# A gated cross-attention and FFN kernel: scalars loaded later, the down projection's tail in pairs on two partition halves, the last output in two column halves

## Chip, cores and metric

The kernel runs on one core of a Trainium2 chip. The metric is the device time of one execution in microseconds (us), the median of several runs.

## The reference

For each of 8 rows of the batch (256 tokens of 1024 numbers), with a context of the same shape as key and value:

```
S[c, d] = dot(ctx[c], layernorm(x)[d]) / 16          # 256 x 256
x = x + tanh(g_xattn) * softmax(S, over c) @ ctx
h = layernorm(x)
gate = fp8(h / s_g) @ gate_w.T * scales        # gate_w: 2752 x 1024
up   = fp8(h / s_u) @ up_w.T * scales          # up_w:   2752 x 1024
hidden = silu(gate) * up
x = x + tanh(g_ffn) * (fp8(hidden / s_d) @ down_w.T * scales)    # down_w: 1024 x 2752
```

fp8() rounds to the 8-bit format and clips at 448. The two gates, three weight scales and three input scales are eight scalars.

## The kernel before

All weights stay in SBUF as bf16: `w_gate` and `w_up` in 11 pairs of 256 inner features, `w_down` in 22 blocks (`KI`) of 128 inner features. 2752 is 21 x 128 + 64, so the last block, number 21, has only `DTAIL` = 64 real rows. The kernel zeroes its other 64 rows of `w_down` (line 304) and multiplies it like the rest.

Each engine has its own instruction list, written out by hand; semaphores (`s_...`) tie them together, and each engine works strictly in the order of its list. A row of the batch goes like this on TensorE (`row`, line 641): for each of 11 pairs p the gate products (`product(b, p, 0)`, into `ps_gate[p % 2]`) and the up products (into `ps_up[p % 2]`), with the next row's attention set in between them; then the down stage. The gate and up tails (pair 10) already run as pairs of matmuls on two column halves of the array (lines 578 and 580), the gate tail into partitions 0 to 63 of its bank, the up tail into partitions 64 to 127 of the other.

ScalarE takes SiLU of the gate bank (`silu`), VectorE multiplies by up (`hidden_product`), and rounds to 8 bits in passes over the pair: exponent, range, add, subtract, clip (`hidden_exponent` ... `hidden_clip`, lines 829 to 858). The result is `hq`, which has the inner features on partitions and 256 tokens along the row. Each pass counts up to `s_hq`.

The down stage computes four groups g = (token tile t, column half h), each 128 tokens by 512 columns, each summed over 22 blocks in a PSUM bank of its own: `ps_down0`, `ps_down1`, `ps_misc0`, `ps_misc1`. In rows 1 to 7 groups 0 and 1 run together, block by block, then group 2, then group 3 (`down`). In row 0 all four run block by block (`down_row0`), since the down weights are still arriving, in 7 pieces: blocks 0 to 5, 6 to 11, then two blocks each, and block 20 with the 64 rows of block 21. VectorE adds each finished group to x (`residual2`, lines 887 to 892), and SyncE stores it; in the last row group by group (`store_half`).

The opening overlaps row 0's attention, row 1's attention and the loading of weights. SyncE's queue loads row 0's x and context, row 1's x, then row 1's transposed x and context into a part of `w_down` that is free until then. ScalarE's queue loads the eight scalars first; ScalarE waits for them, takes the two tanh, and goes on to copy row 0's transposed context out of PSUM (`context_rows`). GpSimd issues the weight loads, which begin when the second tile of row 1's x has landed. TensorE transposes x, the context and the mean of row 0 itself (`turn_x`, `turn_context`, `turn_mean`). `factors` (line 692) on VectorE makes the scale factors of the scalars.

Of the kernel before, what the change touches and what calls it, by code (L numbers as in the profile page):

```python
# [40 lines left out]
def gated_xattn_ffn(nc, x, x_t, ctx, ctx_t, scalars, gate_main, gate_tail, up_main, up_tail,  # L41
# [5 lines left out]
    with es:  # L47
# [80 lines left out]
        s_pad = sem("padding_zeroed")  # L128
# [83 lines left out]
        def _(sp):  # L212
# [34 lines left out]
            for t in range(TT):  # L247
                load_x(1, t, s_x_first[1][t])
            load_xt(1, xT_row1, s_xt_row1)
# [3 lines left out]
            sp.wait_ge(s_wd[last_piece], 32)  # L253
# [32 lines left out]
            for g in range(NG):  # L286
                store_half(BATCH - 1, g)
            for t in range(TT):
                sp.wait_ge(s_store[t], 16 * (BATCH - 1 + HALVES))

        @block.gpsimd
        def _(pool):
# [11 lines left out]
            pool.memset(w_down[DTAIL:P, KI - 1, :], 0.0).then_inc(s_pad, 1)  # L304
            pool.wait_ge(s_pad, 1)
# [32 lines left out]
            pool.dma_start(w_down[0:DTAIL, KI - 1, :], down_tail).then_inc(s_wd[last_piece], 16)  # L338
# [7 lines left out]
        def _(act):  # L346
            act.dma_start(sc[:, :], scalars.to_broadcast([P, 8])).then_inc(s_scal, 16)
            act.wait_ge(s_scal, 16)
            act.activation(fac[:, 0:2], sc[:, 0:2], ACT.Tanh).then_inc(s_tanh, 1)

# [49 lines left out]
            for t in range(TT):  # L400
                context_rows(t)
            exps(0, 0)
# [41 lines left out]
        def _(pe):  # L444
# [139 lines left out]
            def down_step(b, g, k):  # L584
                t, h = divmod(g, HALVES)
                m = pe.matmul(down_bank(b, g)[:, :], hq[:, k, t * P:(t + 1) * P],  # L586
                              w_down[:, k, h * 512:(h + 1) * 512], start=(k == 0), stop=(k == KI - 1))
                if k == KI - 1:
                    m.then_inc(s_down, 1)

            def down_row0():
                pe.wait_ge(s_x1, 2 * NG)
                for k in range(KI):
                    if k % 2 == 0:
                        pe.wait_ge(s_hq, k // 2 + 1)
                    if k in piece_from:
                        i = piece_from.index(k)
                        pe.wait_ge(s_wd[i], 32 if i == last_piece else 16)
                    for g in range(NG):
                        down_step(0, g, k)  # L600
# [5 lines left out]
                    if k == 17:  # L606
                        q_transposes(1, 3)

            def down(b, groups):
                if 0 in groups:  # L610
                    pe.wait_ge(s_out, NG * b)
                for k in range(KI):
                    if 0 in groups and k % 2 == 0:
                        pe.wait_ge(s_hq, PAIRS * b + k // 2 + 1)
                    for g in groups:
                        down_step(b, g, k)
# [6 lines left out]
            turn_mean(0)  # L623
# [6 lines left out]
            pe.wait_ge(s_pad, 1)  # L630
# [10 lines left out]
            def row(b, following):  # L641
# [29 lines left out]
        def _(dve):  # L671
# [139 lines left out]

            def hidden_product(b, p):
# [6 lines left out]
                else:  # L819
# [4 lines left out]
                    v = act_sb[0:DTAIL, p % 2, SEQ:2 * SEQ]  # L824
                    dve.scalar_tensor_tensor(out=v, in0=ps_up[p % 2][DTAIL:2 * DTAIL, SEQ:2 * SEQ],
                                             scalar=fac[0:DTAIL, 3:4], in1=v, op0=ALU.mult, op1=ALU.mult)\
                        .then_inc(s_h, 1)

            def hidden_exponent(b, p):
                dve.wait_ge(s_h, PAIRS * b + p + 1)  # L830
                high = act_sb[:, p % 2, :].bitcast(u16).rearrange("p (n two) -> p n two", two=2)[:, :, 1]
                at["exponent"] = mark(dve.tensor_scalar(hmag[:, p % 2, :].bitcast(u16), high, 0x7F80, 0x0040,  # L832
                                                        ALU.bitwise_and, ALU.bitwise_or))

            def hidden_range(p):
                need(at["exponent"])
                m = hmag[:, p % 2, :]
                at["magnitude"] = mark(dve.tensor_scalar(m, m, 1.5 * MIN_NORMAL, 1.5 * 2.0 ** 8, ALU.max, ALU.min))

            def hidden_add(p):  # L840
                need(at["magnitude"])
                v = act_sb[:, p % 2, :]
                at["sum"] = mark(dve.scalar_tensor_tensor(out=v, in0=hmag[:, p % 2, :], scalar=ROUND, in1=v,  # L843
                                                          op0=ALU.mult, op1=ALU.add))

            def hq_pair(p):
                return hq[:, 2 * p:2 * p + 2, :].rearrange("p a n -> p (a n)")

            def hidden_subtract(b, p):
                if p == 0 and not first(b):  # L850
                    dve.wait_ge(s_down, NG * b)
                need(at["sum"])
                at["rounded"] = mark(dve.scalar_tensor_tensor(out=hq_pair(p), in0=hmag[:, p % 2, :], scalar=-ROUND,  # L853
                                                              in1=act_sb[:, p % 2, :], op0=ALU.mult, op1=ALU.add))
# [85 lines left out]
            def row(b, i, following):  # L940
# [71 lines left out]
                for g in range(NG):  # L1012
                    residual2(b, g, i)

# [42 lines left out]
```

## Time and profile before

| what | us |
|---|---|
| median of 3 runs (lowest, highest) | 591.9 (591.7, 592.33) |
| profiled execution: its own time | 591.6 |
| profiled execution: span of the trace | 589.5 |
| TensorE busy | 579.7 |
| VectorE busy | 479.6 |
| ScalarE busy | 174.1 |

The span runs from the first to the last instruction that the profiler recorded. Matmuls are pipelined: one matmul's own duration includes a tail that overlaps the next, so a matmul's share of TensorE's time is read from the distance of starts. Some matmul records may be missing.

### The profile page before, as it was taken

The page shows a single profiled execution, that of the slowest core. Times are in us where ns is not written, and L with a number is a line of the kernel's source. Part 1 is how long each engine was busy: PE and PEld are TensorE (multiplying, and loading weights), DVE is VectorE, ACT ScalarE, POOL GpSimd, SP SyncE. Part 2 cuts the span into 40 slices and gives each one's busy share as a digit, 9 for nine tenths or more (in the row PEclk, how much of TensorE's full clock was granted, in tenths as well). Part 3 has the DMA queues.
Part 4 walks back from the last instruction along what each step waited for, and adds up shares of the span by engine and source line. Part 5 has one row for each costly group of instructions (what it writes and reads, how often), then busy time and mean ns, then how long its engine had stood idle before and what let it go on. Part 6 is the DMA issues. An engine that isn't in the chain of part 4 may idle for free.

```text
span 589.5 us, 10058 instructions
## 1 busy us (share of the span) xinstructions
PE 579.7 (98%) x4031; PEld 421.3 (71%) x4048; DVE 479.6 (81%) x1047; ACT 174.1 (30%) x219; POOL 43.5 (7%) x73
## 2 busy tenths in 40 slices
PE   7999999999999999999999999999999999999997
PEld 7658865886748776587756868478674886748863
DVE  4998996878988689796897879977899778986861
ACT  2084145131431324223431224312153131431210
POOL 3452100100001000010000100000000100000000
PEclk9999999999999999999999999999999999999999
DMA  8999998832045220532117221180212500040001
GB/s 308 272 212 213 211 213 185 334 134 73 1 93 192 73 72 19 131 136 71 71 23 190 72 72 71 36 236 27 86 42 54 160 0 0 1 107 37 1 1 71
DMA packets 41677, 63.43 MB, mean 108 GB/s; under 512 B 29040, under 2 KB 29040, under 8 KB 40496
## 3 DMA queue, kind: packets, MB, share of 16 engines
q1 hardware_dynamic: 35456, 46.14, 25.4%
q0 software_dynamic: 6048, 16.91, 14.6%
q8 instruction: 16, 0.26, 0.2%
q14 instruction: 13, 0.11, 0.0%
q10 hardware_dynamic: 144, 0.00, 0.0%
HBM read 65.28 MB, written 8.39 MB: 125 GB/s over the span
## 4 chain that ended last, share of the span: by engine, by line
PE 88%; DMA 8%; DVE 3%; issue 1%; POOL 0%
PE ps_up L573 22%; PE ps_gate L573 22%; PE ps_down L586 12%; PE ps_misc L586 12%; PE ps_misc L485 9%; PE ps_misc L517 7%; DMA w_down<-down_main 7%; PE ps_gate L578 1%; DMA x_row<-x 1%; DVE w_down L869 1%; PE ps_gate L517 1%; PE ps_up L517 1%; DVE xT L753 0%; DVE qrow L878 0%; DVE stats L710 0%
## 5 line engine op out<-in xcount | busy, mean ns | idle before, releaser
L573 PE MATMUL ps_gate<-qT,w_gate 128*128 128x256 bf16 x1344 | 161.3, 273 | 0.3 <-issue 0.3
L573 PE MATMUL ps_up<-qT,w_up 128*128 128x256 bf16 x1344 | 161.1, 273 | 0.2 <-ACT qT L384 0.2
L573 PEld LDWEIGHTS ps_gate<-qT,w_gate 128*128 128x128 bf16 x1344 | 131.2, 98 | 21.2 <-issue 4.5
L573 PEld LDWEIGHTS ps_up<-qT,w_up 128*128 128x128 bf16 x1344 | 130.6, 98 | 21.2 <-issue 5.0
L393 ACT ACTIVATE act_sb<-ps_gate,fac 128x512 f32<-128x512 f32 x80 | 54.7, 686 | 253.6 <-DVE hq L858 150.8
L817 DVE SCALAR_TENSOR_TENSOR act_sb<-ps_up,fac,act_sb 128x512 f32<-128x512 f32 x80 | 59.8, 748 | 40.0 <-PE ps_up L573 35.0
L586 PE MATMUL ps_misc<-w_down,hq 128*128 128x512 bf16 x344 | 80.1, 379 | 0.4
L586 PE MATMUL ps_down<-w_down,hq 128*128 128x512 bf16 x343 | 78.8, 379 | 1.2 <-DMA w_down<-down_main 0.7
L586 PEld LDWEIGHTS ps_misc<-w_down,hq 128*128 128x128 bf16 x352 | 34.4, 98 | 41.6
L586 PEld LDWEIGHTS ps_down<-w_down,hq 128*128 128x128 bf16 x352 | 34.2, 98 | 40.1 <-issue 1.2
L843 DVE SCALAR_TENSOR_TENSOR act_sb<-hmag,act_sb 128x512 f32<-128x512 bf16 x88 | 60.3, 685 | 0.9
L853 DVE SCALAR_TENSOR_TENSOR hq<-hmag,act_sb 128x512 bf16<-128x512 bf16 x88 | 59.9, 680 | 0.0
L309 POOL TENSOR_TENSOR rstd<-veps,nhalf 128x1 f32<-128x1 f32 x32 | 24.4, 763 | 442.6 <-DVE veps L719 442.6
L485 PE MATMUL ps_misc<-ctxT,xT 128*128 128x256 f32 x224 | 50.0, 380 | 0.7 <-ACT ctxT L354 0.3
L369 ACT ACTIVATE zmag<-x_row,nm2r,rs2r 128x1024 bf16<-128x1024 f32 x28 | 34.6, 1238 | 51.8 <-DVE qrow L884 51.4
L710 DVE BATCH_NORM_STATS2 stats<-x_row 128x6 f32<-128x512 f32 x64 | 41.0, 682 | 7.0 <-DMA x_row<-x 6.5
L485 PEld LDWEIGHTS ps_misc<-ctxT,xT 128*128 128x128 f32 x224 | 41.6, 190 | 6.9 <-DVE xT L753 1.3
L517 PE MATMUL ps_misc<-ctx_sb,qrow 128*128 128x512 f32 x96 | 43.2, 593 | 0.0
L832 DVE TENSOR_SCALAR hmag<-act_sb 128x512 uint16<-128x512 uint16 x88 | 36.9, 419 | 0.3
L878 DVE SCALAR_TENSOR_TENSOR qrow<-zmag,xT 128x1024 bf16<-128x1024 bf16 x28 | 34.1, 1219 | 0.5 <-PE ps_up L554 0.2
L374 ACT ACTIVATE xT<-x_row,nm,rs 128x1024 f32<-128x1024 f32 x28 | 34.4, 1228 | 0.0
L869 DVE SCALAR_TENSOR_TENSOR xT<-zmag,xT 128x1024 f32<-128x1024 bf16 x28 | 34.1, 1217 | 0.2 <-issue 0.2
(103 smaller groups left out, 401.2 us busy)
## 6 DMA issues: line engine op xcount, KB each, us to landing
x_row<-x SPq DMA_DIRECT2D x16, 512.0 KB, 4.2
out<-x_row SPq DMA_DIRECT2D x14, 512.0 KB, 6.9
xT<-x_t SPq DMA_DIRECT2D x6, 1024.0 KB, 6.8
ctxT<-ctx_t SPq DMA_DIRECT2D x12, 512.0 KB, 4.7
ctx_sb<-ctx SPq DMA_DIRECT2D x6, 1024.0 KB, 4.9
w_gate<-gate_main POOLq DMA_DIRECT2D x10, 512.0 KB, 18.6
w_up<-up_main POOLq DMA_DIRECT2D x10, 512.0 KB, 20.5
w_down<-down_main POOLq DMA_DIRECT2D x2, 1536.0 KB, 37.8
```

The costliest lines, as they stand in the source:

```text
L369: act.activation(zmag_slot(a, j), xs[i][:, t, :], ACT.Identity, bias=nm2r[:, t, w:w + 1], scale=rs2r[:, t, w:w + 1]).then_inc(s_zmag, 1)
L393: act.activation(act_sb[:, p % 2, :], ps_gate[p % 2][:, :], ACT.Silu, scale=fac[:, 2:3]).then_inc(s_silu, 1)
L485: m = pe.matmul(ps_misc[t][:, 0:SEQ], left[:, k, t * P:(t + 1) * P], right[:, k, :], start=(k == 0), stop=(k == KD - 1))
L517: m = pe.matmul(attend_bank(a, g)[:, :], probs_of(a)[:, t, c * P:(c + 1) * P], right[:, t, h * 512:(h + 1) * 512], start=(t == 0), stop=(t ...
L573: m = pe.matmul(bank[p % 2][:, i * SEQ:(i + 1) * SEQ], wt[:, p, k, i * P:(i + 1) * P], qT[:, w, k, :], start=(k == 0), stop=(k == KD - 1))
L586: m = pe.matmul(down_bank(b, g)[:, :], hq[:, k, t * P:(t + 1) * P], w_down[:, k, h * 512:(h + 1) * 512], start=(k == 0), stop=(k == KI - 1))
L710: n = mark(dve.bn_stats(stats[group(a)][:, t, h, :], xs[i][:, t, h * 512:(h + 1) * 512]))
L817: dve.scalar_tensor_tensor(out=v, in0=ps_up[p % 2][:, :], scalar=fac[:, 3:4], in1=v, op0=ALU.mult, op1=ALU.mult).then_inc(s_h, 1)
L832: at["exponent"] = mark(dve.tensor_scalar(hmag[:, p % 2, :].bitcast(u16), high, 0x7F80, 0x0040, ALU.bitwise_and, ALU.bitwise_or))
L843: at["sum"] = mark(dve.scalar_tensor_tensor(out=v, in0=hmag[:, p % 2, :], scalar=ROUND, in1=v, op0=ALU.mult, op1=ALU.add))
L853: at["rounded"] = mark(dve.scalar_tensor_tensor(out=hq_pair(p), in0=hmag[:, p % 2, :], scalar=-ROUND, in1=act_sb[:, p % 2, :], op0=ALU.mul ...
L869: row_at["sum", j] = mark(dve.scalar_tensor_tensor(out=v, in0=zmag_slot(a, j), scalar=1.5 * MIN_NORMAL * ROUND, in1=v, op0=ALU.max, op1=AL ...
```

## The change

The scalars are loaded by SyncE's queue, behind row 1's x, and the tanh comes after ScalarE's copies of the context. The zeroing of the padding and its semaphore are gone. The width of VectorE's other passes over pair 10 changes like that of the one shown below (`width`). The 64 tail rows of the down weights are loaded twice, on partitions 0 to 63 and 64 to 127; the hidden tail of tokens 0 to 127 is written to partitions 0 to 63, that of tokens 128 to 255 to partitions 64 to 127. The down stage sums 21 full blocks, and the tails are matmul pairs over 64 partitions each: in rows 1 to 7 between groups (0, 1) and group 2, where they close the banks of groups 0 and 1 and open those of groups 2 and 3; in row 0 after block 20. In the last row group 3 is two halves of 256 columns, each with its own bank, residual and store. The transposition of row 0's first mean stands between the two halves of the first context tile.

```diff
@@ sync
             for t in range(TT):
                 load_x(1, t, s_x_first[1][t])
+            sp.dma_start(sc[:, :], scalars.to_broadcast([P, 8])).then_inc(s_scal, 16)
             load_xt(1, xT_row1, s_xt_row1)
...
-            sp.wait_ge(s_wd[last_piece], 32)
+            sp.wait_ge(s_wd[last_piece], 48)
...
-            for g in range(NG):
+            for g in range(NG - 1):
                 store_half(BATCH - 1, g)
+            for c in range(2):
+                sp.wait_ge(s_out, NG * BATCH + c)
+                cs = slice(512 + c * 256, 768 + c * 256)
+                sp.dma_start(out[BATCH - 1, P:2 * P, cs], xs[(BATCH - 1) % NX][:, 1, cs]).then_inc(s_store[1], 16)
@@ gpsimd
-            pool.memset(w_down[DTAIL:P, KI - 1, :], 0.0).then_inc(s_pad, 1)
-            pool.wait_ge(s_pad, 1)
...
-            pool.dma_start(w_down[0:DTAIL, KI - 1, :], down_tail).then_inc(s_wd[last_piece], 16)
+            for t in range(TT):
+                pool.dma_start(w_down[t * DTAIL:(t + 1) * DTAIL, KI - 1, :], down_tail).then_inc(s_wd[last_piece], 16)
@@ scalar
-            act.dma_start(sc[:, :], scalars.to_broadcast([P, 8])).then_inc(s_scal, 16)
-            act.wait_ge(s_scal, 16)
-            act.activation(fac[:, 0:2], sc[:, 0:2], ACT.Tanh).then_inc(s_tanh, 1)
...
-                    act.activation(act_sb[0:DTAIL, p % 2, SEQ:2 * SEQ], ps_gate[p % 2][0:DTAIL, SEQ:2 * SEQ],
-                                   ACT.Silu, scale=fac[0:DTAIL, 2:3]).then_inc(s_silu, 1)
+                    for t in range(TT):
+                        last = act.activation(act_sb[t * DTAIL:(t + 1) * DTAIL, p % 2, SEQ:SEQ + P],
+                                              ps_gate[p % 2][0:DTAIL, SEQ + t * P:SEQ + (t + 1) * P],
+                                              ACT.Silu, scale=fac[0:DTAIL, 2:3])
+                    last.then_inc(s_silu, 1)
             for t in range(TT):
                 context_rows(t)
+            act.wait_ge(s_scal, 16)
+            act.activation(fac[:, 0:2], sc[:, 0:2], ACT.Tanh).then_inc(s_tanh, 1)
             exps(0, 0)
@@ tensor
+                    if t == 0 and h == 1:
+                        turn_mean(0)
...
+            def down_tails(b, h, opens, closes):
+                for t in range(TT):
+                    g = t * HALVES + h
+                    rows = slice(t * DTAIL, (t + 1) * DTAIL)
+                    m = pe.matmul(down_bank(b, g)[:, :], hq[rows, KI - 1, 0:P],
+                                  w_down[rows, KI - 1, h * 512:(h + 1) * 512],
+                                  start=(opens and t == 1), stop=(closes or t == 0))
+                    if closes or t == 0:
+                        m.then_inc(s_down, 1)
...
             def down_row0():
                 pe.wait_ge(s_x1, 2 * NG)
-                for k in range(KI):
+                for k in range(KI - 1):
...
                     for g in range(NG):
-                        down_step(0, g, k)
+                        down_step(0, g, k, k == 0, False)
...
+                for h in range(HALVES):
+                    down_tails(0, h, False, True)
...
+            def last_bank(c):
+                return (ps_misc[1], ps_up[0])[c][:, 0:256]
+            def last_tails():
+                pe.matmul(ps_down[1][:, :], hq[0:DTAIL, KI - 1, 0:P], w_down[0:DTAIL, KI - 1, 512:1024],
+                          start=False, stop=True).then_inc(s_down, 1)
+                for c in range(2):
+                    cs = slice(512 + 256 * c, 768 + 256 * c)
+                    pe.matmul(last_bank(c), hq[DTAIL:P, KI - 1, 0:P], w_down[DTAIL:P, KI - 1, cs],
+                              start=True, stop=False)
+            def last_step(k, c):
+                cs = slice(512 + 256 * c, 768 + 256 * c)
+                m = pe.matmul(last_bank(c), hq[:, k, P:2 * P], w_down[:, k, cs], start=False, stop=(k == KI - 2))
+                if k == KI - 2:
+                    m.then_inc(s_down, 1)
...
                 down(b, (0, 1))
                 if following:
                     pe.wait_ge(s_x1, NG * a + NG)
+                down_tails(b, 0, True, False)
+                if following:
+                    down_tails(b, 1, True, False)
+                else:
+                    last_tails()
                 down(b, (2,))
-                down(b, (3,))
+                if following:
+                    down(b, (3,))
+                else:
+                    for c in range(2):
+                        for k in range(KI - 1):
+                            last_step(k, c)
@@ vector
-                    v = act_sb[0:DTAIL, p % 2, SEQ:2 * SEQ]
-                    dve.scalar_tensor_tensor(out=v, in0=ps_up[p % 2][DTAIL:2 * DTAIL, SEQ:2 * SEQ],
-                                             scalar=fac[0:DTAIL, 3:4], in1=v, op0=ALU.mult, op1=ALU.mult)\
-                        .then_inc(s_h, 1)
+                    for t in range(TT):
+                        v = act_sb[t * DTAIL:(t + 1) * DTAIL, p % 2, SEQ:SEQ + P]
+                        last = dve.scalar_tensor_tensor(
+                            out=v, in0=ps_up[p % 2][DTAIL:2 * DTAIL, SEQ + t * P:SEQ + (t + 1) * P],
+                            scalar=fac[t * DTAIL:(t + 1) * DTAIL, 3:4], in1=v, op0=ALU.mult, op1=ALU.mult)
+                    last.then_inc(s_h, 1)
...
+            def width(p):
+                return 2 * SEQ if p < FULL else SEQ + P
...
-                m = hmag[:, p % 2, :]
+                m = hmag[:, p % 2, 0:width(p)]
...
-                dve.wait_ge(s_down, NG * b + g + 1)
+                dve.wait_ge(s_down, NG if first(b) else NG * b + g + 1)
...
-                for g in range(NG):
+                for g in range(NG if following else NG - 1):
                     residual2(b, g, i)
+                if not following:
+                    for c in range(2):
+                        dve.wait_ge(s_down, NG * BATCH + c)
+                        at = xs[i][:, 1, 512 + 256 * c:768 + 256 * c]
+                        dve.scalar_tensor_tensor(out=at, in0=(ps_misc[1], ps_up[0])[c][:, 0:256], scalar=fac[:, 4:5],
+                                                 in1=at, op0=ALU.mult, op1=ALU.add).then_inc(s_out, 1)
```

## Rows read from the trace of the kernel before

**Rows 1.** The page, parts 1 and 2: busy time, and granted clock in 40 slices
```profile
PE 579.7 (98%) x4031; PEld 421.3 (71%) x4048; DVE 479.6 (81%) x1047; ACT 174.1 (30%) x219; POOL 43.5 (7%) x73
...
PEclk9999999999999999999999999999999999999999
```

**Rows 2.** The waits of the whole span: total us, times, longest
```profile
DVE act_sb L817 <- PE ps_up L573: 35.0, 29, 2.8
...
PEld ps_gate L578 <- issue: 1.7, 8, 0.2
...
PE ps_down L586 <- DMA w_down<-down_main: 0.7, 1, 0.7
```

**Rows 3.** The chain that ended last, in order of time: start us, us
```profile
47.71 41.15 DMA w_down<-down_main
...
106.50 1.75 PE ps_up L573 x16
...
156.59 9.44 PE ps_down L586 x43
```

**Rows 4.** TensorE's timeline, down stage of row 0 and tail products of row 1
```profile
89.00 0.59 PE L586 MATMUL ps_down<-w_down,hq 128*128 128x512 bf16 x2 [0.69 <-DMA w_down<-down_main]
...
102.87 0.59 PE L586 MATMUL ps_down<-w_down,hq 128*128 128x512 bf16 x2
...
153.52 1.04 PE L573 MATMUL ps_gate<-qT,w_gate 128*128 128x256 bf16 x8
154.49 0.30 PE L578 MATMUL ps_gate<-qT,w_gate 128*64 128x256 bf16 x1
154.50 0.30 PE L580 MATMUL ps_up<-qT,w_up 128*64 128x256 bf16 x1
...
155.28 0.27 PE L580 MATMUL ps_up<-qT,w_up 128*64 128x256 bf16 x1
155.49 1.05 PE L573 MATMUL ps_up<-qT,w_up 128*128 128x256 bf16 x8
```

**Rows 5.** Groups of instructions by shape: total busy us, mean ns of one
```profile
L586 PE MATMUL ps_misc<-w_down,hq 128*128 128x512 bf16 x344 | 80.1, 379 | 0.4
...
L586 PEld LDWEIGHTS ps_misc<-w_down,hq 128*128 128x128 bf16 x352 | 34.4, 98 | 41.6
...
L891 DVE SCALAR_TENSOR_TENSOR x_row<-ps_misc,fac,x_row 128x512 f32<-128x512 f32 x16 | 11.8, 746 | 14.6 <-PE ps_misc L586 14.6
...
L822 DVE SCALAR_TENSOR_TENSOR act_sb<-ps_up,fac,act_sb 128x256 f32<-128x256 f32 x8 | 3.8, 477 | 0.0
```

**Rows 6.** The end: VectorE's last operation, and the last row's stores (us to landing)
```profile
586.21 0.75 DVE L891 SCALAR_TENSOR_TENSOR x_row<-ps_misc,fac,x_row 128x512 f32<-128x512 f32 x1 [4.00 <-PE ps_misc L586]
...
out<-x_row SPq DMA_DIRECT2D x4, 256.0 KB, 2.0
```

**Rows 7.** Windows: busy of each engine, clock, then DMA share and GB/s
```profile
5.00:6.00 1.00, 0.00 (x0) 0.00 (x0) 0.00 (x0) 0.16 (x1) 0.00 (x0) 1.00 0.98 401
...
90.00:95.00 5.00, 5.00 (x36) 2.68 (x34) 4.57 (x7) 3.38 (x4) 0.00 (x0) 1.00 1.07 215
...
100.00:102.00 2.00, 2.00 (x16) 1.13 (x15) 0.00 (x0) 0.85 (x2) 0.00 (x0) 1.00 0.12 24
```

**Rows 8.** Timeline of the opening: GpSimd's first weight load, scores, first exponentials
```profile
13.10 0.74 POOL L313 DMA_DIRECT2D w_gate<-gate_main  x1 [4.15 <-DMA x_row<-x]
...
16.48 3.72 PE L485 MATMUL ps_misc<-ctxT,xT 128*128 128x256 f32 x16 [0.34 <-DVE xT L753]
...
17.55 0.56 ACT L360 ACTIVATE qrow<-ps_misc,nmx,srstd 128x256 f32<-128x256 f32 x1 [5.74 <-DVE nmx L784]
```

**Rows 9.** Timeline of row 1's down stage: last hidden clip, last q clip, up product
```profile
162.91 0.29 DVE L858 TENSOR_SCALAR hq<-hq 128x512 bf16<-128x512 bf16 x1
...
171.77 0.43 DVE L884 TENSOR_SCALAR qrow<-qrow 128x1024 bf16<-128x1024 bf16 x1
...
177.11 1.15 PE L573 MATMUL ps_up<-qT,w_up 128*128 128x256 bf16 x9
```

More of the change, by code:

```diff
@@ L597, in down_row0 @@
                         i = piece_from.index(k)
-                        pe.wait_ge(s_wd[i], 32 if i == last_piece else 16)
+                        pe.wait_ge(s_wd[i], 48 if i == last_piece else 16)
                     for g in range(NG):
-                        down_step(0, g, k)
+                        down_step(0, g, k, k == 0, False)
                     if k == 11:
@@ L611, in down @@
                     pe.wait_ge(s_out, NG * b)
-                for k in range(KI):
+                for k in range(KI - 1):
                     if 0 in groups and k % 2 == 0:
@@ L615, in down @@
                     for g in groups:
-                        down_step(b, g, k)
+                        down_step(b, g, k, k == 0 and 0 in groups, k == KI - 2 and 0 not in groups)
             pe.wait_ge(s_zeros, 1)
@@ L622, in _ @@
             turn_context(0)
-            turn_mean(0)
             turn_context(1)
@@ L629, in _ @@
             attend_opening(1)
-            pe.wait_ge(s_pad, 1)
             for p in range(PAIRS):
@@ L661, in row @@
                     pe.wait_ge(s_x1, NG * a + NG)
-                down(b, (2,))
-                down(b, (3,))
+                down_tails(b, 0, True, False)
[3 more added lines that the diff above has]
+                    last_tails()
+                down(b, (2,))
+                if following:
+                    down(b, (3,))
+                else:
+                    for c in range(2):
+                        for k in range(KI - 1):
+                            last_step(k, c)
             row(1, True)
@@ L823, in hidden_product @@
                                              op0=ALU.mult, op1=ALU.mult)
[L824 to L827 removed]
+                    for t in range(TT):
[4 more added lines that the diff above has]
+                    last.then_inc(s_h, 1)
             def hidden_exponent(b, p):
                 dve.wait_ge(s_h, PAIRS * b + p + 1)
[L831 to L832 removed]
+                high = act_sb[:, p % 2, 0:width(p)].bitcast(u16).rearrange("p (n two) -> p n two", two=2)[:, :, 1]
+                at["exponent"] = mark(dve.tensor_scalar(hmag[:, p % 2, 0:width(p)].bitcast(u16), high, 0x7F80, 0x0040,
                                                         ALU.bitwise_and, ALU.bitwise_or))
@@ L841, in hidden_add @@
                 need(at["magnitude"])
-                v = act_sb[:, p % 2, :]
-                at["sum"] = mark(dve.scalar_tensor_tensor(out=v, in0=hmag[:, p % 2, :], scalar=ROUND, in1=v,
+                v = act_sb[:, p % 2, 0:width(p)]
+                at["sum"] = mark(dve.scalar_tensor_tensor(out=v, in0=hmag[:, p % 2, 0:width(p)], scalar=ROUND, in1=v,
                                                           op0=ALU.mult, op1=ALU.add))
             def hq_pair(p):
-                return hq[:, 2 * p:2 * p + 2, :].rearrange("p a n -> p (a n)")
+                return hq[:, 2 * p:2 * p + 2, :].rearrange("p a n -> p (a n)")[:, 0:width(p)]
             def hidden_subtract(b, p):
@@ L852, in hidden_subtract @@
                 need(at["sum"])
-                at["rounded"] = mark(dve.scalar_tensor_tensor(out=hq_pair(p), in0=hmag[:, p % 2, :], scalar=-ROUND,
-                                                              in1=act_sb[:, p % 2, :], op0=ALU.mult, op1=ALU.add))
+                at["rounded"] = mark(dve.scalar_tensor_tensor(out=hq_pair(p), in0=hmag[:, p % 2, 0:width(p)], scalar=-ROUND,
+                                                              in1=act_sb[:, p % 2, 0:width(p)], op0=ALU.mult, op1=ALU.add))
             def hidden_clip(p):
```

9 lines of the change are left out of this document (4 added, 5 removed).

## Prediction

> **What bounds the kernel now.** I read the page first, then the waits, the chain that ended last, TensorE's timeline around the down stage, the DMA windows of the opening, and the end. The page is to show one engine as the bound: TensorE is busy 98% of the span, at the full granted clock in all 40 slices [rows 1]. That alone doesn't say that it never waits for others; the waits do. In the whole span its down matmuls waited once for a transfer, 0.7 us, while VectorE waits 35.0 us for up products [rows 2]. So from row 1 on, a slot taken from TensorE is taken from the time, as long as nothing else becomes late. The chain names the exception: from 47.71 to 88.86 us it is a transfer of down weights, not work [rows 3].
>
> A slot's size is read from a run of matmuls less the tail of its last one. In the down stage of row 1, 43 matmuls of 512 columns take 9.44 us; one lasts 0.379 by itself, so 42 steps take 9.06 us: 0.2157 us a slot [rows 3, 5]. A full 256-column product takes 1.75 / 16 = 0.1093 us [rows 3]. A down stage is 88 x 0.2157 = 18.98 us.
>
> **The change, part by part. The tail.** Block 21 of the inner dimension has 64 real rows; today it costs four 512-column slots in each row of the batch, half of the array multiplying zeros. The change puts the tail of the second 128 tokens on partitions 64 to 127, beside a second copy of the weights, so that matmuls come in pairs on two row halves, into different banks. If a pair shares a slot, four slots become two: minus 2 x 0.2157 = 0.431 us.
>
> No row of before shows a pair on row halves. The nearest is the pair on column halves of lines 578 and 580, and it shows two things [rows 4]. The partners start 0.01 us apart, and eight pairs need little more than eight slots of a single 256-column matmul: they share them. But entering and leaving costs. Eight full products from 153.52 would hand over at 153.52 + 8 x 0.109 = 154.39; the first pair starts at 154.49, 0.10 late. The last pair starts at 155.28 and the next full matmul at 155.49 instead of 155.39: another 0.10. From 154.39 to 155.49 are 1.10 us where 8 x 0.1093 = 0.87 would do. I take 0.22 us a visit, as the rounded 0.23 may be 0.01 too much; the feeding queue stands 0.2 us at each of the eight entries with nothing to wait for [rows 2]. The Trainium skill (TensorEngine Tiling (Array Packing), Key Properties) says that a change of tiling mode drains TensorE, which speaks against a visit as short as two pairs; for column halves this trace agrees, with its 0.22 us. By no drain at all the sum would be better by rival (1)'s amount.
>
> For row halves the visit is bounded from both sides: nothing, or the emptied array plus an exposed load of weights each way. From rows: a 512-column matmul lasts 0.379 us for a slot of 0.216, a tail of 0.163, and a load takes 0.098 [rows 5]; both ways 2 x 0.26 = 0.52 us. I take the 0.22 of column halves, as the same composition overstates those by more than double (0.27 - 0.11 + 0.10, twice, 0.52) [rows 4, 5]. Net: 0.431 - 0.22 = 0.211 us for each of rows 0 to 6, 1.48 us in all.
>
> **Row 7** has a second pair of one 512 against two of 256 columns, still one slot, and then takes its last group as 42 matmuls of 256 columns: 42 x 0.1093 = 4.59 against 21 x 0.2157 = 4.53, plus 0.06. Net 0.211 - 0.06 = 0.15 us.
>
> **The end.** Now VectorE needs 0.75 us for the last 512 columns, from 586.21; the 256 KB land 2.0 us after their issue, and 0.5 us later the span ends [rows 6]. Afterwards the last piece has 256 columns: the 256-column operation of the same kind out of PSUM takes 0.477 instead of 0.746 us [rows 5], minus 0.27. The transfer has half the bytes: at the 401 GB/s of the full DMA engines [rows 7] 256 KB are 0.6 us of the 2.0, so halving saves between 0 (all is latency) and 0.3; I take 0.2, as most of it should be bytes. The first half is out 21 slots of 256 columns, 2.3 us, earlier, longer than its own 2.0 us. The end gives 0.47 us.
>
> **The opening.** The scalars leave ScalarE's queue for SyncE's, behind the second tile of row 1's x. Behind them in that queue stand the loads of row 1's transposed x and of its context, each issued one issue later; but the DMA engines are full from 5 us on [rows 7], so a later issue only waits less in line. The x tile they follow had landed by 13.10, when GpSimd went on to the weights. The tanh and, queued behind it on ScalarE, the first exponentials now wait for the scalars; the exponentials ran at 17.55 after 5.74 us of idleness [rows 8], so there are 4 us between. VectorE uses the factors later still. The transposition of the first mean moves ahead of the second half of the context: VectorE centres its first tile earlier, while ScalarE's third copy, which the first scores also want, comes one transposition (0.1 to 0.2 us) later. At the scores of tile 1 (16.48, released by VectorE's centring [rows 8]) between 0 and 0.5 us may be gained; I take 0.3. The zeroing of the padding stood in GpSimd's idle time, and its wait was long over when TensorE came to it.
>
> None of this counts in the sum, for a gate stands behind it. TensorE does blocks 0 to 5 of row 0's down stage and then stands 0.69 us, until 89.00, for the second piece of down weights [rows 4]. The DMA engines work at a share near 1 from 5 us to about 100 us [rows 7]: the landing is set by bytes, not by TensorE. Arriving earlier makes the stand longer. Without that cover the opening would be worth its 0.3 us; and it could be 0.7 us worse before it showed. The scalars are 4 KB, so moving them moves the landing by next to nothing, unless they slow the first transfers while the engines still fill up: 0 to 0.3 us for the better.
>
> **The added waits.** The second copy of the tail weights adds 128 KB to the end of the weight stream: at the 215 GB/s at which it runs, 0.6 us [rows 7]. The stream ends at about 100 us; with it 100.6 to 101, and TensorE wants block 20 at 102.87 [rows 4], about 2 us to spare. SyncE's x loads for row 2 wait behind it by those 0.6 us, into engines that are then nearly empty (share 0.12 [rows 7]). GpSimd issues one transfer more and then waits for VectorE anyway. Row 0's four residuals now wait for all tails, up to three slots (0.65 us) more for the first; VectorE has 35.0 us of waiting for up products to take it from [rows 2]. In rows 1 to 6 the tails also stand behind the wait for the next row's attended x, moved up by two slots from where it was passed without a stall. They want pair 10 quantised before block 20, as today: VectorE has it at 163.2, TensorE asks 40 slots after 156.37, at 165.0 [rows 9]. VectorE's four passes over that pair shrink from 512 to 384 columns, while one operation of 256 becomes two of 128: less work, hidden; ScalarE's added activation is hidden too, before 163.2. The last turned q of a row is clipped at 172.2; its turning is issued then, and the up product that wants it starts at 177.11 [rows 9]; TensorE's end of this gap moves up by 0.2 us of 4.9. So nothing new is late in rows 1 to 6.
>
> **The sum**: 1.48 + 0.15 + 0.47 = 2.10 us. Against the profiled execution's own 591.6 (span 589.5 and 2.1 around it) that is 589.5; the three runs shown lie 0.1 to 0.7 above it, median 591.9. I say 589.7.
>
> **Rivals.** (1) Row halves need no emptying: a visit costs nothing, 8 x 0.22 = 1.8 us more, 587.9. For it: these pairs load weights of full width, unlike the column halves, and the two halves only split the summed dimension. Against it: the rows show a price at the only change of layout there is. The Trainium skill (TensorE: Matmul & The Clock Gate, Part 3) has row tiles overlap with starts about 4 ns apart and adds no other time to a pack; an estimate by that rule would be this rival's. (2) The visit costs up to its upper bound, 0.52 us: 8 x 0.30 = 2.4 less gained, 592.1, about no change. The tail breaks even at a visit of 0.431 us. For it: only two pairs, and loads of full width that may lie bare. Against it: column halves pay under half of that composition. (3) The other side: the partners don't share a slot, because both write all 128 partitions, where column halves write 64 each. Then no slot is saved, 8 x 0.431 = 3.45 less gained, 593.1, slower. It decides from a pair of 0.35 us on, where (4 x 0.2157 - 0.22 - 2 x 0.35) x 8 = -0.46 uses up the end's gain. Against it: the column pairs' starts, 0.01 us apart. (4) The opening's gain does reach the end, as the weight stream fills up and lands earlier: 0.3 us more, 589.4.
>
> **Chances.** Forecast 0.50, (1) 0.20, (2) 0.12, (3) 0.10, (4) 0.08. The likeliest alone reaches from 589.3 (the transfer saves 0.3, the ramp some) to 590.4 (0.1 more per visit). The range for 8 in 10 takes in (1) and most of (2) and leaves (3) out: 587.8 to 591.7. Within 0.2%, 1.2 us, a measurement of this kernel can't tell from no change. Faster: forecast, (1), (4), less what strays, 0.77; same: (2) and strays, 0.13; slower: (3), 0.10.
>
> **What would show it.** Right: in each row two pairs whose partners start some ns apart, the second pair 0.22 us after the first; 0.87 us from the last full matmul's start to the next one's (a slot, two pairs and the visit's 0.22); the stand for the second weight piece longer than 0.7 us with its end still near 89.0; a last residual of 0.48 us. Wrong: a partner 0.2 us behind the other, a visit that adds more than 0.43 us to its two slots, or a new wait ahead of a product.

## The result and the profile after

Seven runs of the changed kernel have a median of 589.55 us (588.92 to 591.33), seven of the kernel before 591.71 us (591.62 to 592.33). The ratio is 0.9966, with a 95% interval of 0.9953 to 0.9978: faster by 0.34%, 2.2 us, where 589.7 was forecast. The profiled execution took 589.55 us, its span is 587.7 instead of 589.5. The kernel before spreads over 0.7 us, the changed one over 2.4; that spread turns out to be a part of the story.

The page, part 1, answers to [rows 1]: TensorE is as full as before, on 3.0 us less work.

```profile
PE 576.7 (98%) x4053; PEld 419.1 (71%) x4070; DVE 479.5 (82%) x1056; ACT 176.4 (30%) x227; POOL 44.3 (8%) x73
```

The tail, where [rows 4] had only column halves. TensorE's timeline of row 1 (start us, us):

```profile
156.77 9.01 PE L592 MATMUL ps_down<-w_down,hq 128*128 128x512 bf16 x41
165.72 0.39 PE L601 MATMUL ps_down<-w_down,hq 64*128 64x512 bf16 x1
165.72 0.39 PE L601 MATMUL ps_misc<-w_down,hq 64*128 64x512 bf16 x1
165.94 0.38 PE L601 MATMUL ps_down<-w_down,hq 64*128 64x512 bf16 x1
165.94 0.38 PE L601 MATMUL ps_misc<-w_down,hq 64*128 64x512 bf16 x1
166.25 9.24 PE L592 MATMUL ps_misc<-w_down,hq 128*128 128x512 bf16 x41
```

Partners start together and the second pair comes 0.22 us after the first: a pair shares a slot. The last full matmul starts at 156.77 + 40 x 0.2157 = 165.40 (the first line holds 41 of 42 matmuls; the record of the first, a slot earlier, is missing), the next at 166.25. These 0.85 us hold its slot and two pairs, 3 x 0.216 = 0.65, and 0.20 for the visit (0.22 was taken). The next row's same line stands at 227.32 in the chain: a row takes 70.55 us where it took 70.77 (227.36 - 156.59 in the chain before).

The waits, where [rows 2] had 0.7 us for down weights (total us, times, longest):

```profile
PE ps_down L592 <- DMA w_down<-down_main: 3.6, 2, 1.9
...
PEld ps_down L601 <- issue: 3.4, 8, 0.4
```

The second line is the queue of weight loads: at each of the eight visits to the row halves it stands 0.4 us with nothing to wait for (0.2 at the column halves of before). The first is two stands, where there was one. The stand of 1.61 us for the first piece of down weights, in the timeline below, is a new wait, which the prediction doesn't have.

And the opening, against [rows 4], [rows 7] and [rows 8]. TensorE's first work on row 0's x in the kernel before, then the timeline of the changed kernel (TensorE, GpSimd, ScalarE):

```profile
6.56 1.94 PE L466 MATMUL ps_down<-ident,x_row 128*128 128x128 f32 x8 [1.98 <-DMA x_row<-x]
```

```profile
4.32 1.06 PE L472 MATMUL ps_down<-ident,x_row 128*128 128x128 f32 x8
...
12.02 0.71 POOL L315 DMA_DIRECT2D w_gate<-gate_main  x1 [5.33 <-DMA x_row<-x]
...
15.14 0.56 ACT L359 ACTIVATE qrow<-ps_misc,nmx,srstd 128x256 f32<-128x256 f32 x1 [1.34 <-DVE nmx L827]
...
82.33 0.38 PE L592 MATMUL ps_down<-w_down,hq 128*128 128x512 bf16 x1 [1.61 <-DMA w_down<-down_main]
...
89.40 0.59 PE L592 MATMUL ps_down<-w_down,hq 128*128 128x512 bf16 x2 [1.95 <-DMA w_down<-down_main]
```

The first exponentials run 2.4 us earlier than at 17.55, and nothing of it is left at block 6: TensorE is released at 89.40 instead of 89.00. The DMA windows show what was exchanged for what. First two windows of the kernel before, then the same two after (DMA share and GB/s are the last two columns):

```profile
2.00:3.00 1.00, 1.00 (x13) 1.00 (x11) 0.00 (x0) 0.44 (x1) 0.94 (x2) 1.00 0.41 50
10.00:12.00 2.00, 1.66 (x13) 1.40 (x13) 1.68 (x4) 1.63 (x3) 0.00 (x0) 1.00 1.06 434
```

```profile
2.00:3.00 1.00, 1.00 (x13) 1.00 (x10) 0.00 (x0) 0.02 (x1) 0.23 (x1) 1.00 0.76 262
10.00:12.00 2.00, 2.00 (x15) 1.80 (x14) 1.93 (x6) 0.00 (x0) 0.00 (x0) 1.00 0.47 161
```

Before, the first transfers crept while the scalars' small packets ran beside them; after, they run at once, and a hole of about 1 us of transfers opens when the scalars' turn comes behind x. That both are the scalars' doing is tested in experiments 1 and 6.

The end, against [rows 6]: VectorE's last operation, and the last two stores with their time to landing:

```profile
584.91 0.48 DVE L1066 SCALAR_TENSOR_TENSOR x_row<-ps_up,fac,x_row 128x256 f32<-128x256 f32 x1 [1.81 <-PE ps_up L640]
```

```profile
out<-x_row SPq DMA_DIRECT2D x2, 128.0 KB, 1.9
```

From TensorE's last result to the end of the span it is 587.7 - 584.88 = 2.82 us, before 589.5 - 586.18 = 3.32.

The ledger of the two spans: block 6 released 0.40 later; row 0 from there to row 1's first product 15.37 instead of 15.59 (-0.22); from there to the last row's down stage 461.10 instead of 462.42 (-1.32, six times 0.22); the last down stage -0.16; the end -0.50. Sum -1.80, the spans' difference. The rest, 0.25 us, lies outside the span (1.85 instead of 2.1 us).

### The profile page after: what moved, and what is told of

It is laid out like the page before. It is cut to its first block, busy times and chain, and to the rows that moved or that the text cites. A ratio compares the mean times of both kernels' runs of the same rounds, so it can differ in the third digit from the quotient of the medians.

```text
span 587.7 us, 10120 instructions
## 1 busy us (share of the span) xinstructions
PE 576.7 (98%) x4053; PEld 419.1 (71%) x4070; DVE 479.5 (82%) x1056; ACT 176.4 (30%) x227; POOL 44.3 (8%) x73
## 4 chain that ended last, share of the span: by engine, by line
PE 88%; DMA 9%; DVE 2%; issue 1%; SPq 0%; ACT 0%; POOL 0%
PE ps_up L579 22%; PE ps_gate L579 22%; PE ps_down L592 12%; PE ps_misc L592 11%; PE ps_misc L491 9%; DMA w_down<-down_main 7%; PE ps_misc L523 7%; PE ps_gate L584 1%; DMA ctx_sb<-ctx 1%; DVE w_down L917 1%; PE ps_down L601 1%; PE ps_gate L523 1%; PE ps_up L523 1%; DVE qrow L926 0%; PE ps_up L640 0%
## 5 line engine op out<-in xcount | busy, mean ns | idle before, releaser
L592 PE MATMUL ps_down<-w_down,hq 128*128 128x512 bf16 x327 | 75.1, 379 | 4.0 <-DMA w_down<-down_main 3.6
L592 PE MATMUL ps_misc<-w_down,hq 128*128 128x512 bf16 x307 | 72.0, 379 | 0.4
L592 PEld LDWEIGHTS ps_down<-w_down,hq 128*128 128x128 bf16 x336 | 32.6, 98 | 41.0 <-issue 4.1
L891 DVE SCALAR_TENSOR_TENSOR act_sb<-hmag,act_sb 128x512 f32<-128x512 bf16 (+1 forms) x88 | 59.3, 674 | 0.9
L901 DVE SCALAR_TENSOR_TENSOR hq<-hmag,act_sb 128x512 bf16<-128x512 bf16 (+1 forms) x88 | 59.0, 671 | 0.3
L592 PEld LDWEIGHTS ps_misc<-w_down,hq 128*128 128x128 bf16 x315 | 30.3, 98 | 38.2 <-issue 2.8
L880 DVE TENSOR_SCALAR hmag<-act_sb 128x512 uint16<-128x512 uint16 (+1 forms) x88 | 36.5, 415 | 0.3
```

Of the source, the lines that this page charges most:

```text
L880: at["exponent"] = mark(dve.tensor_scalar(hmag[:, p % 2, 0:width(p)].bitcast(u16), high, 0x7F80, 0x0040, ALU.bitwise_and, ALU.bitwise_or))
```

## The experiments

Eleven kernels in three groups, each group on one chip beside runs of the kernel before (591.69, 591.63 and 591.67 us there): experiments 1 to 4, then 5 and 6, then 7 to 9.

**1. The scalars' move alone.**

```diff
+            sp.dma_start(sc[:, :], scalars.to_broadcast([P, 8])).then_inc(s_scal, 16)
...
-            act.dma_start(sc[:, :], scalars.to_broadcast([P, 8])).then_inc(s_scal, 16)
```

With it go the tanh (behind `context_rows`) and `turn_mean(0)` (between the halves of `turn_context(0)`).

> The kernel before, with only the scalars' load moved behind row 1's x, the tanh behind the context copies, and the mean's transposition moved. Theory (the gate): in the trace after, row 0's first x landed at 4.3 us instead of 6.5 and TensorE came to the down stage 2.4 us sooner, yet stood for the second down piece until 89.4 instead of 89.0. So this alone gives no gain: 591.3 to 592.3, with the scores 2.2 to 2.4 us earlier, 3 to 4 us of standing for down weights (3.6 in the trace after), and the later start of block 6 at 88.7 to 89.5. Rival (the opening counts): the time falls by 1 to 2.4 us, to 589.3 to 590.7, and a part of the change's 2.2 us is its doing. Under the gate theory the first x's early landing must show here too; if it doesn't, it came from elsewhere.

Measured: 592.49 us (591.35 to 593.53), ratio 1.0015 (1.0006 to 1.0024): slower by 0.8 us. Neither theory had that sign. The early first x is there, and so are the hole and a late release:

```profile
2.00:3.00 1.00, 1.00 (x13) 1.00 (x11) 0.00 (x0) 0.01 (x1) 0.94 (x2) 1.00 0.80 287
10.00:12.00 2.00, 2.00 (x16) 1.82 (x15) 1.93 (x6) 0.00 (x0) 0.24 (x1) 1.00 0.40 147
```

```profile
83.30 0.59 PE L588 MATMUL ps_down<-w_down,hq 128*128 128x512 bf16 x2 [2.84 <-DMA w_down<-down_main]
...
90.03 0.59 PE L588 MATMUL ps_down<-w_down,hq 128*128 128x512 bf16 x2 [1.40 <-DMA w_down<-down_main]
```

The gate held: an opening 2.3 us faster became 4.2 us of standing. This part of the change is a loss. It moves three things at once, the load, the tanh and the mean; experiment 6 leaves the last two moved and changes the load alone.

**2. The tails alone.**

```diff
+                down_tails(b, 0, True, False)
+                down_tails(b, 1, True, False)
                 down(b, (2,))
                 down(b, (3,))
```

The rest of the tails' part is as in the change; scalars, mean and last output are as before.

> The kernel before, with only the down tails in pairs on two row halves (21 blocks and two pairs; scalars, mean and last output as before). Theory: 0.21 to 0.22 us a row, period 70.55 instead of 70.77, so 8 x 0.215 = 1.7 us less than before, 590.0; a visit adds 0.20 us to two slots. Rival: part of the 2.2 us is the opening's or the run's spread, and this gives under 1.2 us.

Measured: 589.51 us (589.31 to 590.0), ratio 0.9961 (0.9948 to 0.9975), 2.2 us less than before. The interval holds the expected 1.7. The typical span falls by 1.9, 0.2 more are outside it.

**3. The last output in halves alone.**

```diff
-                down(b, (3,))
+                if following:
+                    down(b, (3,))
+                else:
+                    for c in range(2):
+                        for k in range(KI):
+                            last_step(k, c)
```

All 22 blocks as before; the last residual and store are in two pieces of 256 columns.

> The kernel before, with only the last output in two column halves (all 22 blocks, 44 matmuls of 256 columns). Theory: VectorE 0.27 less, transfer 0.1 to 0.2 less, TensorE 44 x 0.109 - 22 x 0.216 = 0.06 more: 0.3 to 0.45 us less than before, 591.3. Rival: the smaller transfer lands no sooner (1.9 instead of 2.0 us in the trace after is all there is) and the gain is 0.2 or nothing.

Measured: 591.39 us (591.22 to 591.61), 0.30 less, ratio 0.9994 (0.9985 to 1.0003): in the expected range, though the interval touches no change. The profile has the shorter residual (0.48 us at 586.50), and a 128 KB store lands in 1.9 us.

**4. Down weights in eleven pieces.**

```diff
-        piece_from = (0, 6, 12, 14, 16, 18, 20)
+        piece_from = tuple(range(0, KI - 1, 2))
```

Everything else is the changed kernel.

> The changed kernel with the down weights in 11 pieces of two blocks (the last of one and the tails) instead of two of six blocks and five of two. Theory (the gate): TensorE comes to row 0's down stage at 80.7 us, when blocks 0 and 1 have landed; a block is 0.86 us of matmuls and about 1.2 us of transfer (7.4 us for six), so it is paced by pieces and ends after the last landing at about 100.7: block 20, then two pairs, 102.4 instead of 104.8 us. 2.0 to 2.4 us less than the changed kernel, 587.2 to 587.5. Rival (the landing of the whole stream or VectorE's row 1 rounding is what binds at the end of row 0): under 0.5 us, with the standing moved to another wait, the transpositions of q or the last piece.

Measured: 589.59 us (588.53 to 589.76), as the changed kernel: my theory of 2 us fell, its rival held. The standing was cut to 2.2 us in four parts, but the last stand is for the last piece, which came at 103.2:

```profile
103.35 0.59 PE L592 MATMUL ps_down<-w_down,hq 128*128 128x512 bf16 x2 [0.63 <-DMA w_down<-down_tail]
```

I had put the last landing at 100.7, from the windows' fall in share. It is read better from SyncE, which waits for exactly that semaphore: it goes on at 100.59 in the kernel before, but at 102.71 in the profile of the changed one. In a second profile of the changed kernel, from experiment 5, it goes on at 101.09: this landing differs by 1.6 us between two executions of one kernel.

```profile
102.71 0.81 SPq L213 DMA_DIRECT2D x_row<-x  x2
```

```profile
101.09 0.81 SPq L213 DMA_DIRECT2D x_row<-x  x2
```

**5. The changed kernel again, and the change without the scalars' move**, on one chip. The second has the scalars, the tanh and the mean where they were.

> The changed kernel once more, on the chip of the three runs beside it. Expected 589.2 to 590.0, with a wider spread than before's, since TensorE stands 3 to 4 us for down weights in row 0 and the end of that standing is a transfer's.

> The changed kernel with the scalars' load, the tanh and the mean's transposition where they were before. The scalars' move alone made the kernel slower by 0.8 us, with a hole in the DMA stream at 10 to 12 us (share 0.40) and block 6 released at 90.0 instead of 89.0. Theory (the small packets take the engines' time wherever they stand in the stream, and behind x nothing runs beside them): this is 0.3 to 0.8 us below the changed kernel, 588.9 to 589.3, the share at 10 to 12 us back at 1.06. Rival (the move costs only where the old tail's time is there): no difference, 589.5.

Measured: 590.1 us (589.09 to 591.16) and 589.33 (589.08 to 589.46). The changed kernel is 1.5 us below the 591.63 of before beside it here (ratio 0.9976, 0.9966 to 0.9986), where the seven runs of the result gave 2.2. The move costs 0.8 us here too, and the spread falls from 2.1 to 0.4 us without it. The share from 10 to 12 us is back at 1.06, and one stand of 1.0 us is left, until 89.04.

**6. The scalars in one packet, with 7 and with 11 pieces.**

```diff
-            sp.dma_start(sc[:, :], scalars.to_broadcast([P, 8])).then_inc(s_scal, 16)
+            sp.dma_start(sc_row[:, :], scalars).then_inc(s_scal, 16)
...
+            pe.matmul(ps_misc[0][:, 504:512], ones[:, :], sc_row[:, :], start=True, stop=True).then_inc(s_spread, 1)
...
+            dve.tensor_scalar(sc[:, :], ps_misc[0][:, 504:512], 1.0, None, ALU.mult).then_inc(s_sc, 1)
```

The load stands first in SyncE's queue; `ones` and `sc_row` are one partition each. The tanh and the mean stay where the change puts them.

> The changed kernel with the eight scalars loaded once, 32 bytes into one partition, ahead of everything, and spread to 128 partitions by one TensorE product with ones and a copy on VectorE. Theory (128 small packets are what slowed the first transfers before and makes the hole behind x after): both are gone. DMA reaches 250 GB/s or more in its third microsecond and stays at a share near 1 from 10 to 12 us, so block 6 is released 1 to 2 us earlier (87.5 to 88.5), row 0 ends at about 103.5, 588.0 to 588.6. Rival (the hole is the change of queue order, or the landing of block 6 is set by something else than the sum of transfers): the release stays at 89 to 90 and the time at 589.5.

> The same with the down weights in 11 pieces. In the run with 11 pieces alone the standing was only shared out: four stands of 0.4 to 0.6 us, the last for the final piece, released at 103.35, and row 0 ended where it did with 7 pieces. Theory (the end of the whole stream binds, so pieces matter only once it is earlier): the stream's last landing comes at 101.5 to 102.2, row 0 ends 2.0 us before the changed kernel's 104.8, and the time is 587.3 to 588.0, 0.3 to 1 us below the run with one packet and 7 pieces. Rival: the finer pieces cost the stream as much as they free TensorE (the last landing was 0.5 us later with 11), and the two runs agree within 0.3 us.

With 7 pieces 589.34 us (588.34 to 590.7), 0.8 below the changed kernel beside it and half the gain expected; with 11 pieces 587.66 (586.96 to 588.21), ratio 0.9930 (0.9917 to 0.9944), as expected. With 7 pieces the fast start is worth nothing over the kernel of experiment 5 (589.34 against 589.33), and its spread is still 2.4 us, so that spread doesn't need the small packets. Experiment 9 has the fine pieces without the fast start. With 7 pieces both effects on the first transfers are there (share 0.86 and 233 GB/s in the third microsecond, share 1.08 from 10 to 12 us), but block 6 is still released at 88.87: in that step the sum of transfers was no good guide. And the profile shows what a long stand can cost besides. TensorE's timeline, then the windows (the column before the last two is the granted clock):

```profile
88.87 1.01 PE L598 MATMUL ps_down<-w_down,hq 128*128 128x512 bf16 x2 [2.05 <-DMA w_down<-down_main]
89.68 1.06 PE L598 MATMUL ps_misc<-w_down,hq 128*128 128x512 bf16 x2
90.53 1.06 PE L598 MATMUL ps_down<-w_down,hq 128*128 128x512 bf16 x2
```

```profile
86.00:88.00 2.00, 0.82 (x4) 0.20 (x2) 1.97 (x6) 1.04 (x1) 0.00 (x0) 1.00 0.89 182
...
90.00:91.00 1.00, 1.00 (x4) 0.33 (x3) 1.00 (x4) 0.21 (x1) 0.00 (x0) 0.50 1.04 209
...
92.00:93.00 1.00, 1.00 (x6) 0.40 (x4) 0.43 (x1) 1.00 (x2) 0.00 (x0) 0.86 1.06 213
93.00:94.00 1.00, 1.00 (x7) 0.41 (x6) 0.00 (x0) 0.16 (x1) 0.00 (x0) 1.00 1.08 217
```

After 2.05 us of standing the clock is at its lower level, 1.2 GHz, until 92.3 (0.86 in the window from 92 to 93 is 0.28 us at half); eight matmuls take 0.43 instead of 0.216 us, 1.7 us lost. A long stand alone doesn't do it: in the profile of experiment 1 TensorE stood 2.84 us, and the clock stayed at 1.00 in every window behind it. The two runs of this kernel with a mean clock of 0.997 took 590.36 and 590.70 us, the three at 1.000 588.34 to 589.34. With 11 pieces no stand is longer than 0.41 us, and all five runs are at 1.000:

```profile
101.54 0.59 PE L598 MATMUL ps_down<-w_down,hq 128*128 128x512 bf16 x2 [0.41 <-DMA w_down<-down_tail]
...
103.03 1.92 PE L585 MATMUL ps_gate<-qT,w_gate 128*128 128x256 bf16 x16
```

Row 1 begins at 103.03 instead of 104.77.

**7. Two visits a row, one pair each**, on the base without the scalars' move.

```diff
                 down_tails(b, 0, True, False)
-                if following:
-                    down_tails(b, 1, True, False)
-                else:
+                if not following:
                     last_tails()
-                down(b, (2,))
+                for k in range(KI - 1):
+                    if following and k == 10:
+                        down_tails(b, 1, True, False)
+                    down_step(b, 2, k, False, k == KI - 2)
```

> The changed kernel with scalars as before (589.3), and in rows 1 to 6 the second pair of tails not behind the first but behind block 9 of group 2: the same slots, two visits to the row halves instead of one. Theory (a visit adds 0.20 us to its slots, however few pairs it has): 6 x 0.20 = 1.2 us more, 590.5, the period of a row 70.75 instead of 70.55. Rival (the 0.20 us belongs to the pairs, 0.10 each, not to entering and leaving): no more time, 589.3.

Measured: 590.71 us (590.42 to 590.83), 1.4 more than the base's 589.33 and 1.3 more than the kernel of experiment 8 beside it: 0.22 to 0.23 us for each of six added visits. The lone pair in TensorE's timeline:

```profile
168.06 0.39 PE L600 MATMUL ps_down<-w_down,hq 64*128 64x512 bf16 x1
168.06 0.39 PE L600 MATMUL ps_misc<-w_down,hq 64*128 64x512 bf16 x1
168.38 2.98 PE L591 MATMUL ps_misc<-w_down,hq 128*128 128x512 bf16 x13
```

The next full matmul comes 0.32 us after the pair, 0.10 more than a slot, whether the visit had one pair or two (0.31 in row 1 above). The price belongs to the visit.

**8. The four tails in the order lower, lower, upper, upper half.**

```diff
-                down_tails(b, 0, True, False)
+                if not following:
+                    down_tails(b, 0, True, False)
                 if following:
-                    down_tails(b, 1, True, False)
+                    for g in range(NG):
+                        t, h = divmod(g, HALVES)
+                        rows = slice(t * DTAIL, (t + 1) * DTAIL)
+                        m = pe.matmul(down_bank(b, g)[:, :], hq[rows, KI - 1, 0:P],
+                                      w_down[rows, KI - 1, h * 512:(h + 1) * 512],
+                                      start=(t == 1), stop=(t == 0))
+                        if t == 0:
+                            m.then_inc(s_down, 1)
```

> The same base, and in rows 1 to 6 the four tail matmuls in the order lower, lower, upper, upper half instead of in turn. Nothing else changes. Theory (partners on different halves share a slot, neighbours on the same half don't): the middle two still share, so three slots, 6 x 0.216 = 1.3 us more, 590.6, period 70.77. Rival (a 64-row matmul of itself takes half a slot, whatever its half): 589.3 as the base; second rival (only pairs issued lower-then-upper from the start share): four slots, 591.9.

Measured: 589.39 us (589.24 to 589.57), the base's time. My theory of three slots fell. The first rival has the time right, and the trace tells how:

```profile
165.45 0.39 PE L701 MATMUL ps_down<-w_down,hq 64*128 64x512 bf16 x1
165.46 0.39 PE L701 MATMUL ps_misc<-w_down,hq 64*128 64x512 bf16 x1
165.68 0.38 PE L701 MATMUL ps_down<-w_down,hq 64*128 64x512 bf16 x1
165.69 0.38 PE L701 MATMUL ps_misc<-w_down,hq 64*128 64x512 bf16 x1
```

The banks `ps_down` belong to the first two tails of the list, `ps_misc` to the last two. The third of the list starts 0.01 us after the first and 0.22 before the second. So each matmul still fills a slot of its half; what isn't kept is the order between halves.

**9. Eleven pieces with the scalars as before.** The edits are those of experiment 4 and of the kernel without the scalars' move in experiment 5.

> The changed kernel with scalars as before and down weights in 11 pieces. In the base TensorE comes to block 6 at 88.1 and is released at 89.04, and the last piece has landed by 101.3. Theory: the stand of 0.98 us goes, TensorE's own path ends row 0 at 103.4 to 103.6, or the last piece, 0.5 us later than with 7, holds it to about 103.8: 0.6 to 1.0 us below the base's 589.3, 588.3 to 588.7; and 0.6 to 1 us above the run with one packet and 11 pieces (587.7), whose opening is 2.4 us faster. Rival (pieces alone do all that the best run does): 587.7.

Measured: 588.24 us (588.09 to 588.58), ratio 0.9943 (0.9929 to 0.9957). Without the small packets' move the fine pieces do give 1.1 us, slightly more than expected; TensorE never stands for down weights, and row 1 begins at 103.37. The best kernel, with one packet, is 0.6 below it. That is what the fast start adds, as far as it goes: the two ran on different chips, and their intervals against before overlap.

## Why the prediction came out as it did

**Right: what bounds the kernel, and the tail.** Rows 1 to 6 are TensorE's, and two slots less a visit come out of each: 0.22 us a row where 0.211 was forecast, over all eight rows the larger part of the gain. The price taken from column halves (0.22) fits row halves (0.20); experiments 7 and 8 show that it is one of the visit and that the slots are shared. The Trainium skill's rule (TensorEngine Tiling (Array Packing), Key Properties), that changing the tiling mode drains TensorE, fits these rows too, with 0.20 us a visit. Rivals (1), (2) and (3) are out: a visit isn't free, it is far from 0.52 us, and no pair waits for its partner. The estimate by the Trainium skill (TensorE: Matmul & The Clock Gate, Part 3), whose pack costs nothing beyond starts about 4 ns apart, was rival (1)'s. The partners' starts agree with it (within 0.01 us), the time of a visit doesn't (0.20 us more), and the measurement decides.

**Right: the last row and the end.** 0.16 us for row 7 (0.15 forecast), 0.50 for the end (0.47). The transfer's half size saved 0.1 where I took 0.2.

**Right in form, wrong in size: the gate behind the opening.** I wrote that the opening is hidden by the stand for the second down piece, and it was; rival (4), that its gain reaches the end, is out, as experiment 1 got slower. But the sentence "moving them moves the landing by next to nothing" failed, and so did the bound of "0 to 0.3 us" on the first transfers. The first exponentials ran 2.4 us earlier where I took 0.3 us for the scores, and TensorE came to stand for the first piece too (1.61 us), a wait that I had listed nowhere. I had judged the scalars by their 4 KB. As 128 packets of 32 bytes they held the first x back by 2.2 us where they stood first (TensorE starts on it at 6.56 before, at 4.32 after), and make a hole of 1 us where they stand now. Net, the move costs 0.8 us in two comparisons on two chips (experiments 1 and 5). I forecast zero. It is the load and not the tanh or the mean: with these two moved and the scalars in one packet (experiment 6) the median is back at 589.34 with 7 pieces, and with 11 pieces it is 587.66 instead of 589.59, the load being the only difference (on two chips). Whether the packets cost by their number or because all 128 read the same 32 bytes, no run tells. The way from the hole to the 0.8 us isn't shown either: block 6 is released at 90.03, 89.40 and 88.85 in three profiles with the hole, and at 88.87 to 89.42 in six without it, all with 7 pieces.

**How the total still came out.** The tail and the end give 2.3 us without the scalars' move (experiment 5: 591.63 to 589.33 are 2.3); I had summed 2.1. The move takes back 0.8, or 0.2 if the 589.55 of the result is set against the 589.33 on another chip. So the forecast 589.7 rests on two misses that cancel: about 0.25 us gained outside the span, which I didn't count, and the scalars' loss. That they cancel is luck, and so is a part of the hit: nine other runs of the same kernel have a median of 590.1 (experiment 5), 0.4 above the forecast. Those 0.25 us show with the tails alone and with the scalars' move alone (typically 1.9 us around the span instead of 2.1), not with the halves alone; what they are stays open.

**Not foreseen: the spread.** With the move TensorE stands 3.6 and 3.9 us in the two profiles of the changed kernel, in two stands each, up to 1.98 us long. Releases differ from execution to execution: block 6 at 89.40 and 88.85 in two profiles of the same kernel, and 89.04, 89.13, 89.16 and 89.42 in four kernels without the move, so that single profiles don't tell 0.4 us. In one profile (experiment 6) such a stand also cost 1.7 us of clock. How the 0.8 us divide between a later landing and the clock isn't settled: the runs of the changed kernel at a mean clock of 1.000 in experiment 5 have a median of 589.81, 0.5 above the version without the move, those at 0.997 lie from 589.98 to 591.16; but runs of the kernel before at 0.997 (591.24 to 592.28) lose little or nothing, so the mean clock alone is no measure.

**The added waits.** The second copy of the tail weights was to delay the stream's end by 0.6 us: in four kernels with it, 7 pieces and no move of the scalars SyncE goes on at 101.28 to 101.66 instead of 100.59, 0.7 to 1.1 later. But the kernel of experiment 1, without that copy, has 101.63, so these figures don't isolate it. In the changed kernel the end came at 102.71 in one profile, for a block wanted at about 103.3, and at 101.09 in the other, for a block wanted at 102.7: 0.6 and 1.6 us to spare, not 2. No other new wait decided.

## What to carry to other kernels

Don't price a small-packet load by its bytes wherever a full DMA stream is what the next stage waits for; here moving it only moved the hole, while loading it once and spreading it on chip removed it. Cut the gate's pieces finely first: that gave 1.1 us here once the scalars' move was out (experiment 9). A faster opening ahead of a paced stream bought nothing with coarse pieces but long stands. Half-height matmuls are worth pairing, at one fixed price per visit, so gather all the pairs of a stage in one visit.

## What the runs showed of the hardware

- Entering and leaving matmuls on row halves costs 0.20 to 0.23 us a visit, with one pair or two, about what column halves cost (0.22).
- A matmul on one row half started ahead of an earlier one of the list on the other half (165.46 against 165.68).
- 128 packets of 32 bytes, all read from the same place, took about 1 us out of the whole DMA stream behind x while showing little busy share (0.40 and 0.47 at 10 to 12 us, where it is 1.06 before and 1.08 with one packet).
- A stand of 2.05 us was followed by 3.4 us at half the granted clock in one profile; stands of 2.84, 1.98, 1.95 and 1.93 us in three others were not.
